# A decoder layer on one core: filter values copied by ScalarE, inputs fetched in earlier stages, statistics taken where x is written, expert bias from a table

**Profile.** One profiled execution on the slowest core, in us unless ns is written; L12 is line 12 of the kernel. 1 busy time (PEld: TensorE's weight loads), 2 busy tenths in 40 slices (PEclk: granted clock), 3 DMA queues, 4 the chain that ended last, 5 costly groups with the idle time before them and its releaser, 6 DMA issues. The chain is left out here.

```text
span 1544.8 us, 28584 instructions
## 1 busy us (share of the span) xinstructions
PE 1182.8 (77%) x9307; PEld 700.7 (45%) x9332; DVE 1010.4 (65%) x1657; ACT 707.2 (46%) x2140; POOL 419.9 (27%) x420
## 2 busy tenths in 40 slices
PE   4995613777701994488888878888888779999998
PEld 2663301255500773255555542333333234666667
DVE  4443476034386387477776764999999835776776
ACT  1334402433341352388888863666666324222230
POOL 1222277373000000000000001889898900000000
PEclk9995556855555996599999996999999968999999
DMA  3001262722100000300000000000000030000000
GB/s 94 0 0 19 36 218 94 247 59 55 40 0 6 1 1 23 93 1 0 0 0 0 0 27 1 0 1 1 0 0 1 0 124 0 8 7 7 7 7 21
DMA packets 64826, 46.30 MB, mean 30 GB/s; under 512 B 38145, under 2 KB 59841, under 8 KB 64193
## 3 DMA queue, kind: packets, MB, share of 16 engines
q1 hardware_dynamic: 59538, 39.86, 8.9%
q10 hardware_dynamic: 5088, 3.61, 0.7%
q0 software_dynamic: 144, 2.10, 0.3%
HBM read 35.07 MB, written 6.29 MB: 27 GB/s over the span
## 5 line engine op out<-in xcount | busy, mean ns | idle before, releaser
L1319 ACT ACTIVATE exp_scores<-p_score,neg_score_max 128x128 f32<-128x128 f32 x512 | 182.7, 387 | 27.8 <-DVE neg_score_max L1382 27.8
L1560 PE MATMUL p_slots_in<-logits,x_slots_in 128*128 128x512 f32 x256 | 133.9, 615 | 30.1 <-ACT x_slots_in L1625 22.5
L1836 ACT ACTIVATE exp_t<-p_comb 128x512 f32<-128x512 f32 x128 | 76.4, 597 | 162.6 <-PE p_comb L1795 128.9
L1804 PEld LDWEIGHTS p_y<-slots_out,exp_t 128*128 128x128 f32 x1024 | 130.8, 192 | 38.3 <-issue 30.9
L1552 PE MATMUL p_logit<-phi_t,x_slots_in_t 128*128 128x512 f32 x256 | 137.4, 627 | 1.3 <-ACT logits L1606 0.8
L1510 POOL TENSOR_TENSOR logits<-logits,slot_max 128x2048 f32<-128x2048 f32 x32 | 116.5, 3641 | 65.5 <-DVE neg_expert_max L1649 41.2
L1793 PE MATMUL p_comb<-x_t,phi_t 128*128 (+1 forms) x256 | 132.5, 600 | 2.0 <-POOL slot_sel L1783 1.8
L1804 PE MATMUL p_y<-slots_out,exp_t 128*128 128x128 f32 x1024 | 131.2, 275 | 1.2
L1649 DVE TENSOR_REDUCE neg_expert_max<-logits 128x32 f32<-128x2048 f32 x32 | 119.2, 3724 | 0.0
L1520 POOL TENSOR_TENSOR logits<-logits,dispatch_sums 128x2048 f32<-128x2048 f32 x32 | 116.5, 3643 | 0.0
L1319 ACT ACTIVATION_READ_ACCUMULATOR exp_scores<-p_score,neg_score_max 128x1 f32 x512 | 115.9, 226 | 0.0
(11 more groups left out here) (254 smaller groups left out, 2371.7 us busy)
## 6 DMA issues: line engine op xcount, KB each, us to landing
toeplitz<-in_fir_taps SPq DMA_DIRECT2D x16, 1024.0 KB, 9.9
kt_qt_b<-qkv SPq DMA_DIRECT2D x32, 128.0 KB, 2.0
expert_w<-in_expert_w SPq DMA_DIRECT2D x1, 4096.0 KB
x_res<-in_x SPq DMA_DIRECT2D x4, 512.0 KB, 11.2
scratch_blocks<-diag_blocks SPq DMA_DIRECT2D x32, 64.0 KB, 1.8
low<-scratch_blocks SPq DMA_DIRECT2D x1, 2048.0 KB
scratch_inv<-inv POOLq DMA_DIRECT2D x1, 2048.0 KB, 7.2
inv_blocks<-scratch_inv SPq DMA_DIRECT2D x128, 16.0 KB, 1.7
```

The source lines that it names most:

```text
L1319: ins = act.activation(e[:, u, h, :], p_s[k][:, j * S:(j + 1) * S], ACT.Exp, bias=nmx[:, u, h:h + 1], accum_out=sm[:, u, h:h + 1])
L1560: mm = pe.matmul(p_x[q][:, :], xs[:, (v - USE) % 2, :], lg[:, (v - USE) % NL, 512 * q:512 * q + 512], start=False, stop=True, skip_group_c ...
L1804: mm = pe.matmul(p_y[u][:, j * D:(j + 1) * D], ec[:, u, k, j * S:(j + 1) * S], g.yt[:, k, :], start=k == 0 and j == 0, stop=k == ET - 1, s ...
```

**Timings so far.**

| what | value |
| --- | --- |
| median of 3 runs | 1550.18 us (1548.35 to 1552.22) |
| profiled execution, time / span | 1547.16 / 1544.8 us |
| mean granted TensorE clock | 0.845 of full speed |
| busy PE, DVE, ACT, POOL | 1182.8, 1010.4, 707.2, 419.9 us |
| inverses and filters, 194 to 298 us | granted clock 0.70, 202 GB/s |
| cross attention: set-up 612 to 638 us, loop 638 to 915 us | clock 0.55, 0.97 |
| experts, 1241 to 1280 us | clock 0.61, 123 GB/s |

**Task.**

```python
# 1. linear attention with filters, 4 heads of 32 (q, k, v after projection, 4 taps, silu)
delta = delta_rule_chunkwise(q, k, v, beta, chunk=32)   # inverts 32x32 unit lower triangles
local_short, local_long = fir(v, firs), fir(v, firl)    # 3 and 63 taps, per channel
stats = concat([_stats(t) for t in (local_short, local_long, delta, v)])
probs = softmax(gelu(concat([hs, stats]) @ gW1 + gb1) @ gW2 + gb2)   # then floor, mix, norm, @ Wo
x = x + attention
# 2. cross attention with the context, 16 heads of 8
s = where(mask == 0, masked, q @ k.T); x = x + (softmax(s) @ v) @ Wo
# 3. soft mixture of experts, 64 experts with 32 slots, 2048 slots
logits = ln(x) @ phi_w.T + phi_b                        # softmax over slots in, over experts out
slots = tanh(ln(dispatch.T @ x)); y = slots @ expert_w + expert_b; x = x + combine @ y
```

**Modification.** In the filter stage the copies of v into channel order go from POOL to ACT, the first toeplitz transfer waits for the triangles' own transfer, and the last turns are unrolled. The mask and the cross-attention weights are fetched in the branch statistics stage, and the context in the gate stage after the last hidden product, into space that is free by then. The mask bias is made in the first four slots of the gate stage. The batch-norm statistics of x are taken by DVE right after each write of x, in the gate stage and in cross attention; the mean and the root for cross attention are finished in the gate stage. In cross attention's loop, DVE does the third copy of transposed scores before the keys. In dispatch, phi's bias is transferred into the last row of phi_t, which takes the place of a product with one row; the expert weights are fetched there too. The expert bias is a table on all partitions, added by DVE when the result leaves PSUM, which takes the place of a product with a selection matrix and of ACT's copy. `mean_and_rstd` keeps only the aggregation and the root. Declarations that move with this are left out below.

```diff
@@ -455,13 +456,6 @@
                 pool.memset(flat[:, :, 0:CH * CH:CH + 1], 1.0).then_inc(zero_done, 1)
-                pool.sem_inc(vr_done, CREDIT)
-                with pool.Fori(0, NCHUNK // 2) as i:
-                    for u in range(2):
-                        c = 2 * i + u
-                        pool.wait_ge(fir_mm, free(c))
-                        pool.tensor_copy(vr[:, u, :, :], g.qkv[:, :, bass.ds(2 * D + c * CG, CG)].rearrange("p b c -> p c b"))\
-                            .then_inc(vr_done, 1)
                 pool.wait_ge(last, 1)
@@ -471,6 +465,7 @@
                              io.blocks.rearrange("b h p j -> (b h) (p j)")).then_inc(low_in, 16)
+                sp.wait_ge(low_in, 16)
                 for c in range(NCHUNK):
@@ -511,9 +506,17 @@
                 act.sem_inc(fir_out, CREDIT)
+                act.sem_inc(vr_done, CREDIT)
+
+                def values(c, u):
+                    act.wait_ge(fir_mm, free(c))
+                    act.activation(vr[:, u, :, :], g.qkv[:, :, bass.ds(2 * D + c * CG, CG)].rearrange("p b c -> p c b"),
+                                   ACT.Copy).then_inc(vr_done, 1)
 
...
                     u = v % 2
+                    if there(c + 1) and there(c):
+                        values(c + 1, 1 - u)
                     if there(c):
@@ -526,6 +529,7 @@
 
+                values(0, 0)
                 turns(act, turn)
@@ -751,13 +755,21 @@
         with nc.Block() as block:
+            @block.sync
+            def _(sp):
+                for n in range(4):
+                    r = slice(8 * n, 8 * n + 8)
+                    sp.dma_start(g.mask[:, r, :], io.mask[r].rearrange("b q k -> q b k")).then_inc(g.mask_in, 16)
+                for t, src in zip(g.xw, (io.xwq, io.xwk, io.xwv, io.xwo)):
+                    sp.dma_start(t[:, :], src).then_inc(g.xw_in, 16)
+
             @block.scalar
...
                         act.wait_ge(sq_used, a - 1)
-                    act.activation(sq[:, a % 2, :].rearrange("p (b d) -> p b d", b=B), branches[a][:, :, :],
+                    act.activation(sq[a % 2][:, :, :], branches[a][:, :, :],
                                    ACT.Square).then_inc(sq_done, 1)
@@ -853,6 +866,10 @@
                     sp.dma_start(onw[h * DH:(h + 1) * DH, :], io.o_norm_w).then_inc(wo_in, 16)
+                sp.wait_ge(hid_mm, P)
+                for n in range(4):
+                    r = slice(8 * n, 8 * n + 8)
+                    sp.dma_start(g.hst[:, r, :], io.ctx[r].rearrange("b k d -> k b d")).then_inc(g.ctx_in, 16)
 
@@ -1042,6 +1061,15 @@
                 dve.tensor_scalar(wo[:, :], wo[:, :], onw[:, 0:1], None, ALU.mult).then_inc(wo_done, 1)
+
+                def mask_bias(n):
+                    r = slice(8 * n, 8 * n + 8)
+                    dve.wait_ge(g.mask_in, 4 * 16)
+                    step.mark(dve.tensor_scalar(g.mbias[:, r, :], g.mask[:, r, :], 0.0, MASKED, ALU.is_equal, ALU.mult))
+                    step.wait()
+                    step.mark(dve.tensor_reduce(g.valid[:, r], g.mbias[:, r, :], AX.X, ALU.max))
+                    step.wait()
+                    step.mark(dve.tensor_scalar(g.valid[:, r], g.valid[:, r], 0.0, None, ALU.is_equal))
 
@@ -1064,6 +1092,8 @@
                         stats_t(s + 1)
+                    if s < 4:
+                        mask_bias(s)
                     q = group(s, 1)
@@ -1085,16 +1115,18 @@
                                           p_o[:, 0:2 * D].rearrange("p (b d) -> p b d", b=2), ALU.add).then_inc(added, 1)
-
-
-
-def mean_and_rstd(dve, step, g, stats, var_done, root_done):
+                        dve.wait_ge(added, i + 1)
+                        for u in range(2):
+                            step.mark(dve.bn_stats(g.bn[:, 2 * i + u, :], g.x[:, 2 * i + u, :]))
+                step.wait()
+                mean_and_rstd(dve, step, g, x_var, x_root)
+
+
+
+def mean_and_rstd(dve, step, g, var_done, root_done):
 
     for b in range(B):
-        step.mark(dve.bn_stats(stats[:, b, :], g.x[:, b, :]))
-    step.wait()
-    for b in range(B):
-        step.mark(dve.bn_aggr(g.mv[:, b, :], stats[:, b, :]))
+        step.mark(dve.bn_aggr(g.mv[:, b, :], g.bn[:, b, :]))
     step.wait()
@@ -1167,20 +1192,11 @@
         with nc.Block() as block:
-            @block.sync
-            def _(sp):
-                for t, src in ((wq, io.xwq), (wk, io.xwk), (wv, io.xwv), (wo, io.xwo)):
-                    sp.dma_start(t[:, :], src).then_inc(w_in, 16)
-                for n in range(4):
-                    r = slice(8 * n, 8 * n + 8)
-                    sp.dma_start(mask[:, r, :], io.mask[r].rearrange("b q k -> q b k")).then_inc(m_in, 16)
-                    sp.dma_start(ctx[:, r, :], io.ctx[r].rearrange("b k d -> k b d")).then_inc(c_in, 16)
-
             @block.gpsimd
...
                 pool.tensor_copy(identb[:, :], g.ident).then_inc(setup, 1)
-                pool.wait_ge(c_in, 4 * 16)
+                pool.wait_ge(g.ctx_in, 4 * 16)
                 pool.sem_inc(ctx_done, CREDIT)
@@ -1353,19 +1367,9 @@
                 step = Steps(dve, dve_x)
-                mean_and_rstd(dve, step, g, stats, var_done, root_done)
-
-                dve.wait_ge(w_in, 4 * 16)
+                dve.wait_ge(g.xw_in, 4 * 16)
                 dve.tensor_scalar(wq[:, :], wq[:, :], XD ** -0.5, None, ALU.mult).then_inc(setup, 1)
 
-                dve.wait_ge(m_in, 4 * 16)
-                step.mark(dve.tensor_scalar(mbias[:, :, :], mask[:, :, :], 0.0, MASKED, ALU.is_equal, ALU.mult))
-                step.wait()
-                step.mark(dve.tensor_reduce(valid[:, :], mbias[:, :, :], AX.X, ALU.max))
-                step.wait()
-                step.mark(dve.tensor_scalar(valid[:, :], valid[:, :], 0.0, None, ALU.is_equal))
-                step.wait()
-                dve.sem_inc(setup, 1)
                 first = step.n
@@ -1413,15 +1417,19 @@
                         maxima(t, u, 3)
+                    if prev:
+                        transposes(t - 1, 2)
                     if nxt:
...
                     if prev:
-                        transposes(t - 1, 2)
                         dve.wait_ge(rst_done, t)
...
                         inputs(t + 2, u)
+                    if there(t - 2):
+                        dve.wait_ge(added, t - 1)
+                        dve.bn_stats(at(g.bn, t - 2), at(g.x, t - 2))
 
@@ -1490,7 +1497,11 @@
                 sp.dma_start(raw[:, :], io.phi_t).then_inc(w_in, 16)
-                sp.dma_start(pb[:, :], io.phi_b.unsqueeze(0)).then_inc(w_in, 16)
+                sp.dma_start(g.phi[D - 1:D, :], io.phi_b.unsqueeze(0)).then_inc(w_in, 16)
+                sp.dma_start(g.ew[:, :, :], io.expert_w).then_inc(g.ew_in, 16)
+                for r in range(4):
+                    sp.dma_start(g.eb[PS * r:PS * r + PS, :, :],
+                                 io.expert_b.rearrange("(k r) d -> r k d", r=4)[r].partition_broadcast(PS)).then_inc(g.eb_in, 16)
 
@@ -1534,8 +1545,7 @@
                         pe.wait_ge(phi_out, q - 1)
-                    pe.matmul(p_l[q % 2][:, :], g.phimap, raw[:, c], start=True, stop=False)
-                    pe.matmul(p_l[q % 2][:, :], g.lastrow[0:1, :], pb[:, c], start=False, stop=True).then_inc(phi_mm, 1)
+                    pe.matmul(p_l[q % 2][:, :], g.phimap, raw[:, c], start=True, stop=True).then_inc(phi_mm, 1)
 
@@ -1698,6 +1702,11 @@
                                       ALU.subtract, ALU.mult).then_inc(ln_done, 1)
+                dve.wait_ge(g.eb_in, 4 * 16)
+                for q in range(QC):
+                    dve.wait_ge(y_mm, q + 1)
+                    dve.tensor_tensor(g.yt[:, 4 * q:4 * q + 4, :], p_x[q][:, :].rearrange("p (k d) -> p k d", k=4),
+                                      eb[:, 4 * q:4 * q + 4, :], ALU.add).then_inc(y_done, 1)
 
@@ -1709,10 +1718,6 @@
                     act.activation(xd[:, 512 * q:512 * q + 512], p_t[q][:, :], ACT.Copy).then_inc(back_done, 1)
-                for q in range(QC):
-                    act.wait_ge(y_mm, q + 1)
-                    act.activation(g.yt[:, 4 * q:4 * q + 4, :].rearrange("p k d -> p (k d)"), p_x[q][:, :],
-                                   ACT.Copy).then_inc(y_done, 1)
 
@@ -1727,18 +1732,16 @@
                     mm.then_inc(back_mm, 1)
-                pe.wait_ge(w_in, 48)
+                pe.wait_ge(g.ew_in, 16)
                 for q in range(QC):
...
 
-                        pe.matmul(p_x[q][:, c], seln[:, 128 * k:128 * k + 128], eb[:, :], start=True, stop=False,
-                                  skip_group_check=True)
                         for r in range(4):
...
                             mm = pe.matmul(p_x[q][PS * r:PS * r + PS, c], xd[:, PS * n:PS * n + PS], ew[:, n, :],
-                                           start=False, stop=True, skip_group_check=True)
+                                           start=True, stop=True, skip_group_check=True)
                     mm.then_inc(y_mm, 1)
@@ -1929,14 +1932,20 @@
```

(61 more changed lines are left out.)

**Estimate beforehand.** Barriers close every stage, so shortening a stage's own chain was taken to come off in full. Terms 34 + 23.5 - 7 + 12 + 8 + 13 = 83.5 us, from 1550 to 1467 us, range 1450 to 1490 us.

**After the run.** The edit saved 5.5% of the run time.

The kernel with the change took 1463.47 us (median of 4 runs, 1462.24 to 1464.74) against 1549.26 us before (1546.88 to 1552.22): a ratio of 0.9452, 95% interval 0.9438 to 0.9465. The profiled execution has a span of 1462.5 us (1544.8 before), so 82.3 us are gone there.

What follows compares the result with a forecast made beforehand.

Steps and rivals of the forecast that it cites:

- the loop of cross attention: Cross attention's loop: the third copy 0.5 us earlier passes on 0.3 to 0.5 us in 30 turns, 12 us; least certain term.
- experts: Expert stage: sixteen bias products of about 0.7 us pitch leave, and PE's 1.5 us transfer wait goes: 13 us gained.
- Main cause: Filter stage: with the copies on ACT, filters run beside DVE's inversion and the store starts at about 256: 34 us gone.
- Cross attention's set-up: Before cross attention's first transpose: statistics, mask wait and bias leave, some 1.5 us remain: 23.5 us gone.
- The gate stage: Gate stage gives back 7 us: aggregation and root at its end 3, statistics between busy DVE operations 4; bias fits idle time.
- Dispatch's set-up: Dispatch, products with phi: four one-row products of 2.07 us leave PE's chain, 8 us gained.
- The way to a slower end: Cross attention: later keys and extra statistics lengthen 32 turns by 3 us each, 96 us, about 1562 us; chance of slower 0.02.

**Why the prediction was right, and where its steps missed.**

The prediction was 1467 us with a range of 1450 to 1490 us; the kernel took 1463.47. Direction, size and main cause were right, but the loop of cross attention gave 8.1 us less than its term, and experts, dispatch and combine gave about 9 us more than theirs. That these errors cancelled, and the sum came out 1.2 us from the span's 82.3 us, was luck.

**Main cause, as predicted.** The largest single gain is the filter stage, 33.7 of 82.3 us: POOL could not copy v while DVE inverted the triangles. One copy took 48.87 us and the other fifteen 0.6 each, and the store of the inverses stood behind them in POOL's list. In the kernel before, the copies (shortest, median and longest in ns) and the first and last DVE operations of the inversion:

```profile
L463 POOL COPY v_channels<-qkv x16: 604/619/48873, 198.2 to 289.3; 128x256 f32 x16
...
201.80 0.35 DVE L546 TENSOR_TENSOR prod<-inv,low 128x62 f32<-128x62 f32 x2 [10.85 <-DMA low<-scratch_blocks]
...
255.96 0.82 DVE L550 TENSOR_TENSOR inv<-inv,prod 128x62 f32<-128x62 f32 x2
```

With only the copies moved to ACT (and the last turns unrolled for them) the kernel before went from 1547.8 to 1512.3 us; with only the copies put back on POOL the changed kernel went from 1463.5 to 1499.6 us. The cause behind it was shown as well: with the copies left on POOL and a short pause after each DVE operation, no copy took longer than 1.08 us and the kernel took 1533.7 us, although the inversion itself was 19 us longer. With the copies on ACT the filters ran beside the inversion and ended 1.6 us after it, as forecast.

The Trainium skill (SBUF — State Buffer, section "Who interferes with whom") says that DVE and GpSimd share one pair of ports, that a DVE instruction with two SBUF inputs contends with a GpSimd instruction that reads SBUF, and that ScalarE has ports of its own. The traces agree: DVE's operations here have two SBUF inputs, and ACT's copies took 0.60 to 0.75 us beside the same inversion. The page tells of a wait for one instruction; here the wait lasted 49 us, over most of a row of 124 overlapped DVE operations, and ended only with the last operations of the row, at 256 us. Two SBUF inputs as the condition rest on the page: no run here put a row of DVE operations with one input beside the copies.

**Early fetches and statistics, as predicted.** Cross attention's set-up was forecast to lose 23.5 us and lost 23.2 (from 25.2 to 2.0), since mask, weights and context were on chip and the bias was made; no run tried these one by one. The gate stage was to give 7 us back and gave 8.5. Up to the first addition to x it took 73.6 us, against 73.8 before, so the mask bias went into idle time of DVE, as said. The first thirteen additions with their statistics, between DVE's busy operations, took 3.2 us more (4 forecast), and aggregation and root at the stage's end 3.9 us (3 forecast). The other 1.5 us are the clock and were in no term: the last additions came 1.80 us apart, where the last three before came 1.29 us apart, and the granted clock was 0.50 there (575 to 583 us) and 1.00 before (607.6 to 612 us). At 0.50 two additions without statistics came 1.80 us apart before, too (605.54 and 607.34), so there the statistics cost nothing.

**The loop of cross attention: mis-sized, 12 us forecast, 3.9 measured.** The step that failed is that a third copy 0.5 us earlier "should pass on 0.3 to 0.5 us in 30 turns". Making the third copy earlier did cut ACT's wait for the maximum from 0.84 to 0.24 us, but only 0.16 us a turn came through (8.50 to 8.34), since another chain stood right behind: PE's input transposes need the one PSUM tile of the projections, which ACT frees with its last operation of the turn, and ACT's q_t needs PE's projection. With that operation put ahead of the last four exponentials the turn fell to 7.90 us and the kernel to 1449.9 us. With the keys ahead of the third copy again, and the rest of the change kept, the kernel took 1470.7 us with turns of 8.51 us, the old length, so the added statistics cost nothing in a turn.

**Experts: mis-sized, 13 us forecast, 17.2 measured.** The bias products and the wait of 1.59 us for transfers left as said, but the term took each of the sixteen bias products at 0.7 us of pitch, and that was too small. Before, one bias product and eight products with expert weights took 1.30 us together:

```profile
1258.24 0.65 PE L1740 MATMUL p_slots_in<-expert_w,slots_d 128*32 128x128 f32 x8
...
1259.54 0.66 PE L1740 MATMUL p_slots_in<-expert_w,slots_d 128*32 128x128 f32 x8
```

The granted clock for the stretch of the products, before and then in two pieces after (columns: PE, PEld, DVE, ACT, POOL busy and count, PEclk, DMA share, GB/s):

```profile
1257.00:1279.00 22.00, 20.97 (x160) 11.17 (x160) 0.00 (x0) 2.23 (x4) 0.00 (x0) 0.50 0.00 1
```

```profile
1191.90:1193.90 2.00, 2.00 (x41) 1.85 (x44) 0.00 (x0) 0.83 (x2) 0.00 (x0) 0.50 0.03 8
...
1195.50:1196.40 0.90, 0.90 (x44) 0.90 (x40) 0.69 (x1) 0.00 (x0) 0.00 (x0) 1.00 0.00 0
```

Before, all of them ran at 0.50 of full speed, that is 1.2 GHz. After, DVE took up the four results, 32 products each, at 1193.96, 1195.54, 1196.41 and 1197.29 us. So 32 products took 1.58 us (0.40 us for eight) while the clock was mostly still at 0.50, and then 0.88 us (0.22 us for eight) at 1.00, that is 2.4 GHz. Two things thus made the gain larger. Without the bias products the others follow more closely even at the lower clock, so that leaving one out was worth 0.9 us and not 0.7; and the clock rose on the way. An estimate from these rows: at 0.50 throughout, the 128 products would have taken about 7 us (twice 0.22 us for eight). The forecast left them 9.8 us (21.0 less sixteen times 0.7), and they took 5.33. So nearly 3 us of the miss are the closer pace and nearly 2 us the clock.

The Trainium skill (TensorE: Matmul & The Clock Gate, section "What's actually happening") says that a gate sets the array's clock by how busy PE has recently been. The trace agrees after the change, where the clock rose after PE had gone from the transposes into the products without a gap and run about half of them. Before, PE stood still for 1.59 us ahead of the products, and the clock stayed at 0.50 through all of them; whether the wait or the bias products kept it there was not separated.

Dispatch's set-up lost 9.5 us and not 8, mostly for the first of the two reasons: the four products with phi, eight passes, took 6.38 us instead of 8, at a granted clock of 0.57 (875.8 to 882.2 us) against 0.50. Dispatch's loop lost 2.1 us and combine 1.1 us, which no term had; the first 20 us of the one ran at 0.86 instead of 0.76, those of the other at 1.00 instead of 0.91.

**The way to a slower end didn't come.** The 3 us a turn that later keys and the statistics might have cost cross attention were not there: a turn got shorter, from 8.50 to 8.34 us.

**What to carry to other kernels.**

- A POOL copy that reads SBUF and has to run beside a long row of DVE operations with two SBUF inputs belongs on ACT (here the kernel went from 1547.8 to 1512.3 us by this alone). Look in the timeline for a merged POOL row that is tens of times longer than its neighbours with the same shape; what hangs behind it in POOL's list, here a store that ends the stage, counts too.
- When one wait of a loop is to be shortened, read which wait comes next on the same engine before giving the whole of it to the sum: here 0.6 us of wait less was worth 0.16 us a turn, until the PSUM tile was freed earlier as well.
- Work that is moved out of a set-up into idle time of the stage ahead comes off in full (cross attention's set-up, 23.2 of 25.2 us); work that lands between busy operations of the same engine is paid again (3.2 us in the gate stage).
- When small products between others are left out, look at the pace of those that remain, and at the granted clock, before taking only their own pitch off: here sixteen were worth 0.9 us each and not 0.7.

**What the runs showed of the hardware that had not been expected.**

- An overlapped row of DVE operations kept POOL out for 47 to 49 us without one turn, while waiting for each operation to end let the copies in with 0.6 to 1.1 us each. The pauses are tiny: in the row with pauses the next pair starts 0.03 us after the last (212.81 + 1.38, then 214.22), and in the row without them 0.08 us before the last has ended (211.91 + 1.08, then 212.91).
- With nothing between them, eight products with expert weights took 0.40 us at a granted clock of 0.57 (mean of that stretch), while eight with one bias product (two passes, 0.79 us) took 1.30 us at 0.50.
- TensorE's granted clock rose from 0.50 to 1.00 inside the 5.3 us of expert products, which followed the transposes without a gap, while the 21.0 us of products of before, with a gap of 1.59 us ahead, ran at 0.50 throughout.
